# Where the taps, the input products and the residual loads stand in a fused convolution, Fourier and attention kernel

## The chip, the cores and the metric

The kernel runs on one core of a Trainium2 chip. The metric is device time in microseconds (us), the median of several runs of the whole kernel. PE is the matmul engine (TensorE), PEld its weight loads, DVE is VectorE, ACT is ScalarE, POOL is GpSimd and SP is SyncE, which issues the DMAs here.

## The reference, cut to what matters

```python
xr = jnp.einsum('bchw,oc->bohw', x, reduce_w) + reduce_b[:, None, None]          # 512 -> 256 channels
xr = lax.conv_general_dilated(xr, dw_w, (1, 1), 'SAME', feature_group_count=MID, ...)  # 3x3, depthwise
xr = relu(batch_norm(xr + dw_b))
fft_feat = jnp.fft.fft2(xr, norm='ortho')
qkv = fft_feat.reshape(Bsz, HEADS, MID // HEADS, HWn)
qn = qkv / norm(qkv)
attn = softmax((einsum('bhcn,bhdn->bhcd', qn, qn) * temperature).real)
out = ifft2(einsum('bhcd,bhdn->bhcn', attn, qkv.real)).real
g = sigmoid(relu(mean(xr) @ gate_w1.T + gate_b1) @ gate_w2.T + gate_b2)
fwm = jnp.fft.ifft2(fft_feat * jnp.fft.fft2(g * xr)).real
fused = jnp.concatenate([out, fwm], axis=1)
y = jnp.einsum('bchw,oc->bohw', fused, post_w) + post_b[:, None, None] + x       # 512 channels
```

x is 16 images of 512 channels by 64 x 64 pixels, float32.

## The kernel before, in words

The 16 images go one after the other through one loop body. Each engine has its own program, and in each of them the same list, made by `unit_order` (line 111), says in which order the units of work come. The first 15 images use the list with the units "A"; the last image uses the list without them (`order_last`), because "A" is work for the next image.

The units of an image: "T1" g transposes rows of the activated image `xr`, "D1" g is the row transform, "G" g the Gram matrix of the attention, "D2" g the forward column transform, "D3" g the inverse column transform, "W" folds the attention into the output weights, "D4" i is the inverse row transform of pixel chunk i (8 chunks of 512 pixels). The output product of a chunk comes in two halves of 256 output channels. "E0" and "E1" multiply the even part of the image (tiles `eh`, `el`) by `wah`, `wal`; "P0" and "P1" add the other branch (tiles `fxh`, `fxl`) in the same PSUM slot. "A" k is the product of chunk k of the next image's x with `reduce_w`. A product of float32 numbers is made as three products of rounded parts (names ending in h and l), so ACT writes the high part and DVE the low part of each operand.

PSUM has three slots of 128 x 1024 (`pslot`), taken in turn by all units that are not in `SLOT_FREE`. A unit on PE waits (`begin`) until the unit three places earlier in the list has been emptied by ACT or DVE. "E0" and "E1" use the slots of their "P0" and "P1", so "E1" of chunk i + 1 waits until DVE has emptied "P1" of chunk i.

What DVE does in the post phase, chunk by chunk: the low parts of "D4" (line 1113), which are called the lows here; the final sum of half 0 (line 1127, two instructions of 128 x 512), some taps, the final sum of half 1, some taps. A tap is one of the 64 steps per image of the depthwise convolution of the next image (line 961, one 128 x 1024 scalar-tensor-tensor). The convolution has four row blocks of 16 taps. `CONV_EARLY` gives the taps that come behind a unit ahead of the post phase, `CONV_PER_POST` those behind each of the 16 final sums. When a row block has all its taps, ACT makes its relu and its squares (`relu` and `squares`, lines 758 and 770) at the next "P" unit of its own list (`relu_at`); "T1" 0 of the next image waits for the relu of all four blocks.

For each half of a chunk ACT also turns the even part round (`turned`, lines 822 and 823), and POOL adds it to half of the residual x in `xs` (line 505). "P0" and "P1" on PE wait for the turned copy, the final sum waits for POOL's addition.

SP works through one list of its own: spectra are written to DRAM and read back in another layout between "D3" and "D4" (`write_columns`, `wait_written`, `read_tiles`), x of the next image is loaded in between (`next_x`), and `residual(0)` and `residual(1)` load x of this image for the final sums of chunks 0 and 1 into the two buffers of `xs`, as soon as chunks 6 and 7 of the next image's x have been split there. SP does not pass an instruction that waits.

Of the kernel before, what the change touches and what calls it, by code (L numbers as in the profile page):

```python
# [23 lines left out]
CONV_ROWS = 16  # L24
NCONV = S // CONV_ROWS
CONV_OPS = len(TAPS) * 2
CONV_EARLY = {("D2", 3): 3, ("D2", 4): 4, ("D2", 5): 4, ("D2", 6): 3, ("D2", 7): 2, ("A", 7): 4}
CONV_PER_POST = [4, 4] + [3] * 12 + [0, 0]
PSLOTS = 3
NST = 4  # L30
SLOT_FREE = ("G", "G2", "E0", "E1")
# [79 lines left out]
def unit_order(with_next):  # L111

    order = []

    def reduce_next(k):
        if with_next:
            order.append(("A", k))

    for g in range(NG):
        order.append(("T1", g))  # L120
        if g >= 3:
            order.append(("G", g - 3))
        if g >= 1:
            order.append(("D1", g - 1))
    order += [("G", 5), ("D1", 7), ("G", 6)]
    reduce_next(0)
    order += [("G", 7), ("CS", 0)]
    for g in range(7):
        order.append(("D2", g))
        if g == 0:  # L130
            order.append(("G2", 0))
        if g >= 1:
            order.append(("D3", g - 1))
        if g < 5:
            reduce_next(g + 1)
        if g == 6:
            order.append(("W", 0))
    order += [("D2", 7)]
    reduce_next(6)
    order += [("D3", 6), ("D3", 7)]  # L140
    reduce_next(7)
    order += [("E0", 0), ("D4", 0), ("E1", 0), ("P0", 0), ("P1", 0), ("D4", 1)]
    for i in range(1, NG):
        order += [("E0", i), ("E1", i)]
        if i + 1 < NG:
            order.append(("D4", i + 1))
        order += [("P0", i), ("P1", i)]
    return order


def build(nc, x, reduce_wt, dw, channel, bias_out, gate_w1t, gate_b1, gate_w2t, post_wt, fourier, signs, identity, out):
# [15 lines left out]
    with ExitStack() as ctx:  # L167
# [192 lines left out]
        def _(sp):  # L360
# [46 lines left out]
            def read_tiles(dst, src, g, full):  # L407
                sp.dma_start(dst[:, g % 2].rearrange("p (j c) -> p j c", j=4),
                             src[:, 4 * g:4 * g + 4, :]).then_inc(full[g % 2], 16)
# [9 lines left out]
            def batch(b, last, more):  # L419
                def next_x(k):  # L420

                    if not last:
                        wait_x_split(k - 2, b + 1)
                        load_x(b + 1, k)

                def residual(k):
                    if not last:
                        wait_x_split(NCH - 2 + k, b + 1)
                    for half in range(2):
                        load_res(b, k, half)  # L430

                if last:
                    for k in range(2):
                        residual(k)
                for g in range(NG):
                    write_rows(g, b, last)
                    if g == 3:
                        next_x(2)
                wait_written(32 * NG // NST, b)
                read_tiles(cols, columns, 0, cols_full)  # L440
                read_tiles(cols, columns, 1, cols_full)
                next_x(3)
                for g in range(NG):
                    if g >= 1:
                        write_columns(g - 1, b, last)
                    if g + 2 < NG:
                        wait_filled(sp, ("D2", g), b, last)
                        read_tiles(cols, columns, g + 2, cols_full)
                    if 4 <= g + 4 < NCH:
                        next_x(g + 4)  # L450
                    if g == 6 and not last:
                        residual(0)
                if not last:
                    residual(1)
                write_columns(NG - 1, b, last)
                wait_written(WR_PER, b)
                read_tiles(back, spectra, 0, back_full)
                read_tiles(back, spectra, 1, back_full)

                for k in range(NCH):  # L460
                    if k + 2 < NG:
                        wait_filled(sp, ("D4", k), b, last)
                        read_tiles(back, spectra, k + 2, back_full)
                    for half in range(2):
                        wait_emptied(sp, (f"P{half}", k), b, last)
                        for dst, src in halves(out, b, k, half, xs[:, k % 2]):
                            sp.dma_start(dst, src).then_inc(stored[half][k % 2], 16)

                        n = 2 * k + half - 1
                        if n >= 0 and n // 2 + 2 < NCH:  # L470
                            kb, hb = n // 2, n % 2
                            sp.wait_ge(stored[hb][kb % 2], stored_count(kb, b))
                            load_res(b, kb + 2, hb)
                for k in range(2):

                    for half in range(2):
                        sp.wait_ge(stored[half][k], stored_count(NCH - 2 + k, b))
                    if more:
                        load_x(b + 2, k)
# [705 lines left out]
```

## Time and profile before

| | before |
|---|---|
| median of 3 runs | 4017.98 us (4009.76 to 4020.56) |
| profiled execution | 4011.72 us, span 4009.5 us |
| PE busy | 3284.5 us (82%) |
| DVE busy | 2574.0 us (64%) |
| ACT busy | 2027.9 us (51%) |
| POOL busy | 375.3 us (9%) |
| DMA queue q1 | 53.6% of 16 engines |
| mean granted TensorE clock | 0.916 |

The shares are means over stages with different limits. The stretch from one image to the next is about 245.6 us (the copy on line 1025, once per image, first starts at 144.7 us and last at 3828.8 us, 15 images later). The span less 16 such images is what lies before the first image's spectra and behind the last image.

### The profile page before, as it was taken

What the parts mean: (1) busy time and instruction counts of PE and PEld (TensorE: products, weight loads), DVE (VectorE), ACT (ScalarE), POOL (GpSimd) and SP (SyncE); (2) the same over time, 40 slices, a digit from 0 to 9 for tenths busy, and PEclk for the clock granted to TensorE, in tenths of its full rate; (3) what the DMA queues carried; (4) which work ended last, traced back from release to release, by engine and by line L of the source; (5) the groups of instructions that cost most, each with busy time, mean ns of one, the idle gap of its engine ahead of it and who ended that gap; (6) DMA issues with size and microseconds to landing.
All of it is one profiled execution on the core that took longest, in us unless ns stands there. A gap on an engine that the chain in (4) does not pass through costs nothing.

```text
span 4009.5 us, 52501 instructions
## 1 busy us (share of the span) xinstructions
PE 3284.5 (82%) x17184; PEld 2442.1 (61%) x17184; DVE 2574.0 (64%) x3305; ACT 2027.9 (51%) x3267; POOL 375.3 (9%) x264
## 2 busy tenths in 40 slices
PE   4487978879788888878888788897888978889788
PEld 3356566565755657566575665756656566565647
DVE  5667565676656757566585666756567665676643
ACT  4553635546364563645537355373553745446352
POOL 0001010010100101001020110201001010010101
PEclk8798989989898998989989899998898989989899
DMA  3345645455554555646556464564555655456566
GB/s 127 91 157 174 189 151 181 152 180 186 160 185 153 175 188 158 192 145 184 174 163 195 147 190 155 178 188 147 175 168 174 189 158 183 148 179 187 160 178 195
DMA packets 539461, 677.52 MB, mean 169 GB/s; under 512 B 46944, under 2 KB 440320, under 8 KB 539136
## 3 DMA queue, kind: packets, MB, share of 16 engines
q1 hardware_dynamic: 539136, 673.46, 53.6%
q8 instruction: 171, 2.80, 0.3%
q14 instruction: 154, 1.26, 0.1%
HBM read 404.90 MB, written 268.44 MB: 168 GB/s over the span
## 4 chain that ended last, share of the span: by engine, by line
PE 42%; issue 19%; DVE 16%; ACT 12%; DMA 7%; SPq 2%; POOL 1%; DVEq 1%; ACTq 0%; POOLq 0%
PE pslot L520 28%; DVE xr L961 8%; PE pslot L715 7%; DVE xs L1127 4%; PE pslot L584 4%; ACT staged L849 2%; DMA columns_to_rows<-staged 2%; ACT pix L829 2%; PE pslot L602 2%; DMA cols<-rows_to_columns 2%; DMA rows_to_columns<-staged 2%; DMA pix<-columns_to_rows 1%; ACT half_sq L852 1%; POOL xs L505 1%; ACT eh L833 1%
## 5 line engine op out<-in xcount | busy, mean ns | idle before, releaser
L961 DVE SCALAR_TENSOR_TENSOR xr<-padded,dw_sb,xr 128x1024 f32<-128x1024 f32 x1024 | 1264.2, 1292 | 0.5
L505 POOL TENSOR_TENSOR xs<-xs,turned 128x512 f32<-128x512 f32 (+1 forms) x256 | 374.0, 1463 | 3625.2 <-ACT turned L823 3622.0
L520 PE MATMUL pslot<-eh,wah 128*128 128x256 f32 (+1 forms) x1152 | 374.3, 325 | 264.9 <-DVE xs L1127 209.1
L822 ACT ACTIVATE turned<-pslot 128x504 f32<-128x504 f32 (+1 forms) x256 | 146.6, 575 | 810.4 <-PE pslot L520 810.4
L1113 DVE SCALAR_TENSOR_TENSOR fxl<-pslot,gate,fxh 128x512 fp32r<-128x512 f32 x256 | 180.3, 746 | 555.0 <-ACT fxh L909 555.0
L948 DVE TENSOR_TENSOR fxl<-xs,fxh 128x1024 fp32r<-128x1024 f32 x256 | 308.2, 1222 | 316.7 <-ACT fxh L738 314.7
L520 PE MATMUL pslot<-fxh,wrh 128*128 128x512 f32 x1024 | 418.5, 409 | 22.7 <-DVE fxl L948 22.7
L520 PEld LDWEIGHTS pslot<-eh,wah 128*128 128x128 f32 x1152 | 255.2, 221 | 294.4 <-DVE xs L1127 228.2
L738 ACT ACTIVATE fxh<-xs 128x1024 fp32r<-128x1024 f32 x256 | 269.4, 1061 | 304.7 <-PE pslot L520 303.5
L520 PE MATMUL pslot<-fxh,pwh 128*128 128x512 f32 x1024 | 414.2, 405 | 1.7 <-DVE fxl L1113 1.2
L1127 DVE SCALAR_TENSOR_TENSOR xs<-pslot,po_b,xs 128x512 f32<-128x512 f32 x512 | 358.5, 743 | 76.8 <-PE pslot L520 68.7
L520 PE MATMUL pslot<-fxl,wrh 128*128 128x512 f32 x1024 | 405.2, 396 | 0.0
L520 PE MATMUL pslot<-fxh,wrl 128*128 128x512 f32 x1024 | 405.0, 396 | 0.0
L520 PE MATMUL pslot<-fxl,pwh 128*128 128x512 f32 x1024 | 404.5, 395 | 0.0
L520 PE MATMUL pslot<-fxh,pwl 128*128 128x512 f32 x1024 | 404.2, 395 | 0.0
L715 PE MATMUL pslot<-dft,pix 128*128 128x128 f32 x2048 | 315.6, 319 | 92.0 <-DMA pix<-columns_to_rows 92.0
L715 PEld LDWEIGHTS pslot<-dft,pix 128*128 128x128 f32 x2048 | 309.7, 238 | 95.2 <-DMA pix<-columns_to_rows 93.8
L520 PE MATMUL pslot<-el,wah 128*128 128x256 f32 (+1 forms) x1152 | 361.3, 315 | 0.0
L520 PE MATMUL pslot<-eh,wal 128*128 128x256 f32 (+1 forms) x1152 | 361.3, 316 | 0.0
L909 ACT ACTIVATE fxh<-pslot,gate 128x512 fp32r<-128x512 f32 x256 | 162.0, 684 | 297.7 <-PE pslot L715 297.7
L584 PE MATMUL pslot<-cols,dft 128*64 128x512 f32 x960 | 260.5, 627 | 33.0 <-DVE Z L1062 27.8
L668 PEld LDWEIGHTS pslot<-ident,xr 128*128 128x128 f32 x1024 | 138.1, 165 | 237.0 <-issue 144.6
(105 smaller groups left out, 5107.1 us busy)
## 6 DMA issues: line engine op xcount, KB each, us to landing
xs<-in_x SPq DMA_DIRECT2D x128, 1024.0 KB, 5.7
xs<-in_x SPq DMA_DIRECT2D x480, 256.0 KB, 3.2
out_y<-xs SPq DMA_DIRECT2D x480, 256.0 KB, 2.4
rows_to_columns<-staged SPq DMA_DIRECT2D x256, 256.0 KB, 3.5
cols<-rows_to_columns SPq DMA_DIRECT2D x128, 512.0 KB, 4.5
columns_to_rows<-staged SPq DMA_DIRECT2D x128, 512.0 KB, 3.3
pix<-columns_to_rows SPq DMA_DIRECT2D x128, 512.0 KB, 4.7
xs<-in_x SPq DMA_DIRECT2D x32, 192.0 KB, 3.4
```

The source lines that it names most:

```text
L505: nc.gpsimd.tensor_tensor(own, own, turned[:, half, :, 0:S * n], ALU.add).then_inc(even_in[half][i % 2], 1)
L520: mm = nc.tensor.matmul(dst, w[a], v[c], start=first and n == 0, stop=last and n == 2, skip_group_check=True)
L584: mm = nc.tensor.matmul(dst, dft[:, D2, made], src, start=True, stop=True, skip_group_check=True)
L668: mm = nc.tensor.transpose(pslot[:, k, C * n + P * t:C * n + P * (t + 1)], xr[:, t, r:r + 2, :].rearrange("p a w -> p (a w)"), ident[:])
L715: mm = nc.tensor.matmul(dst[:, :, n, :], back[:, i % 2, C * n + P * t:C * n + P * (t + 1)], m, start=(n == 0), stop=True, skip_group_check ...
L738: nc.scalar.activation(fxh[:, tiles, :], xs[:, k % 2, tiles, :], ACT.Copy).then_inc(x_high, 1)
L822: nc.scalar.activation(dst[:, :, 0:n, 1:S], src[:, :, 3:(3 - n if n < 4 else None):-1, S - 1:0:-1], ACT.Copy)
L909: a = nc.scalar.activation(fxh[:, CT * (i % 2) + t, :], pslot[:, k, CH * t:CH * (t + 1)], ACT.Copy, scale=gate[:, t:t + 1])
L948: nc.vector.tensor_tensor(fxl[:, tiles, :], xs[:, k % 2, tiles, :], fxh[:, tiles, :].bitcast(F32), ALU.subtract).then_inc(x_low, 1)
L961: nc.vector.scalar_tensor_tensor(out=conv_out(t, j), in0=conv_view(t, j, tap), scalar=dw_sb[:, t, tap:tap + 1], in1=conv_out(t, j), op0=AL ...
L1113: low = nc.vector.scalar_tensor_tensor(out=fxl[:, CT * (i % 2) + t, :], in0=pslot[:, k, CH * t:CH * (t + 1)], scalar=gate[:, t:t + 1], in1 ...
L1127: add = nc.vector.scalar_tensor_tensor(out=xs[:, i % 2, o, :], in0=pslot[:, k, CH * m:CH * (m + 1)], scalar=po_b[:, o:o + 1], in1=xs[:, i ...
```

## The change

Three things move, and no instruction is added or taken away. The taps get other places: 22 instead of 20 stand ahead of the post phase, and in the post phase one stands between the two final sums of a chunk and five behind them, where three and three stood (in chunk 0 one and two instead of four and four, in chunk 7 three between the sums instead of none). The units "A" 6 and "A" 7 come behind "D3" 7. On SP the residual loads come behind the first two reads of `back`.

```diff
-CONV_EARLY = {("D2", 3): 3, ("D2", 4): 4, ("D2", 5): 4, ("D2", 6): 3, ("D2", 7): 2, ("A", 7): 4}
-CONV_PER_POST = [4, 4] + [3] * 12 + [0, 0]
+CONV_EARLY = {("D2", 2): 2, ("D2", 3): 4, ("D2", 4): 4, ("D2", 5): 1, ("D2", 6): 1, ("A", 6): 5, ("A", 7): 5}
+CONV_PER_POST = [1, 2] + [1, 5] * 6 + [3, 0]
...
-    order += [("D2", 7)]
+    order += [("D2", 7), ("D3", 6), ("D3", 7)]
     reduce_next(6)
-    order += [("D3", 6), ("D3", 7)]
     reduce_next(7)
...
                     if 4 <= g + 4 < NCH:
                         next_x(g + 4)
-                    if g == 6 and not last:
-                        residual(0)
-                if not last:
-                    residual(1)
                 write_columns(NG - 1, b, last)
                 wait_written(WR_PER, b)
                 read_tiles(back, spectra, 0, back_full)
                 read_tiles(back, spectra, 1, back_full)
+                if not last:
+                    residual(0)
+                    residual(1)
```

DVE, from the final sum of half 0 of a middle chunk, before (line 1127 is the final sum, 961 a tap, 960 and 309 set up waits):

```order
L1127 SCALAR_TENSOR_TENSOR xs<-pslot,po_b,xs 128x512 x2
L960 REGISTER_ALU
L961 SCALAR_TENSOR_TENSOR xr<-padded,dw_sb,xr 128x1024
L960 REGISTER_ALU
L961 SCALAR_TENSOR_TENSOR xr<-padded,dw_sb,xr 128x1024
L960 REGISTER_ALU
L961 SCALAR_TENSOR_TENSOR xr<-padded,dw_sb,xr 128x1024
L309 REGISTER_ALU
L1127 SCALAR_TENSOR_TENSOR xs<-pslot,po_b,xs 128x512 x2
```

The same place now (the lines have moved up by two: 1125 is the final sum, 959 a tap):

```order
L1125 SCALAR_TENSOR_TENSOR xs<-pslot,po_b,xs 128x512 x2
L958 REGISTER_ALU
L959 SCALAR_TENSOR_TENSOR xr<-padded,dw_sb,xr 128x1024
L308 REGISTER_ALU
L1125 SCALAR_TENSOR_TENSOR xs<-pslot,po_b,xs 128x512 x2
```

Two of the three taps that stood ahead of the final sum of half 1 now stand behind it, where five follow.

SP, from the write of "D3" 6 to the reads for "D4", before (line 399 writes spectra, 387 loads the residual of chunk 1, 408 reads spectra back; the residual of chunk 0 stands ahead of the first row):

```order
L399 DMA columns_to_rows<-staged 128x4x256
L372 REGISTER_ALU
L387 ISA
L387 DMA xs<-in_x 128x2x256
L387 ISA
L387 DMA xs<-in_x 128x2x256
L387 ISA
L387 DMA xs<-in_x 128x2x256
L387 ISA
L387 DMA xs<-in_x 128x2x256
L314 REGISTER_ALU
L399 DMA columns_to_rows<-staged 128x4x256
```

The same place now:

```order
L398 DMA columns_to_rows<-staged 128x4x256 x2
L404 REGISTER_ALU
L407 DMA pix<-columns_to_rows 128x1024 x2
L371 REGISTER_ALU
L386 ISA
L386 DMA xs<-in_x 128x2x256
```

Both last writes now follow each other, the two reads come next, and all ten residual loads stand behind them.

## Rows read from the trace of the kernel before

**Rows 1.** The page, busy time by engine and three groups of PE instructions

```profile
PE 3284.5 (82%) x17184; PEld 2442.1 (61%) x17184; DVE 2574.0 (64%) x3305; ACT 2027.9 (51%) x3267; POOL 375.3 (9%) x264
L520 PE MATMUL pslot<-eh,wah 128*128 128x256 f32 (+1 forms) x1152 | 374.3, 325 | 264.9 <-DVE xs L1127 209.1
L715 PE MATMUL pslot<-dft,pix 128*128 128x128 f32 x2048 | 315.6, 319 | 92.0 <-DMA pix<-columns_to_rows 92.0
```

**Rows 2.** Busy time by stretch: window, length, engines, PEclk, DMA share, GB/s

```profile
1231.43:1264.13 32.70, 26.64 (x137) 20.50 (x137) 16.71 (x16) 13.97 (x18) 0.99 (x1) 0.90 0.45 143
1264.13:1286.39 22.26, 15.44 (x82) 13.86 (x81) 13.61 (x14) 8.48 (x20) 4.96 (x3) 0.77 0.31 96
1286.39:1300.62 14.23, 12.06 (x68) 10.76 (x66) 11.30 (x12) 2.60 (x6) 2.53 (x2) 0.88 0.51 157
1300.62:1313.29 12.67, 10.50 (x67) 9.21 (x66) 11.01 (x12) 7.94 (x18) 2.03 (x3) 1.00 0.53 172
3938.40:3991.80 53.40, 52.57 (x322) 46.07 (x321) 21.14 (x30) 13.00 (x31) 12.84 (x10) 1.00 0.75 237
```

**Rows 3.** Timeline of PE: start, length, instruction, idle before

```profile
1231.43 1.94 PE L584 MATMUL pslot<-cols,dft 128*64 128x512 f32 x8 [2.08 <-DVE Z L1062]
1242.70 0.50 PE L520 MATMUL pslot<-fxh,wrh 128*128 128x512 f32 x1
...
1257.32 3.78 PE L715 MATMUL pslot<-dft,pix 128*128 128x128 f32 x16 [6.06 <-DMA pix<-columns_to_rows]
...
1280.90 0.58 PE L520 MATMUL pslot<-eh,wah 128*128 128x256 f32 x1 [3.80 <-DVE fxl L1113]
...
1310.05 0.39 PE L520 MATMUL pslot<-eh,wah 128*128 128x256 f32 x1 [2.17 <-DVE xs L1127]
1311.59 1.95 PE L715 MATMUL pslot<-dft,pix 128*128 128x128 f32 x16
1313.29 0.48 PE L520 MATMUL pslot<-fxh,pwh 128*128 128x512 f32 x1
```

**Rows 4.** Timeline of SP and of ACT between "D3" 7 and "D4" 0

```profile
1245.16 2.51 SPq L387 DMA_DIRECT2D xs<-in_x  x4
1247.78 0.41 SPq L399 DMA_DIRECT2D columns_to_rows<-staged  x1
1243.52 1.92 ACT L897 ACTIVATE staged<-pslot 128x1024 f32<-128x1024 f32 x2
```

**Rows 5.** Timeline of DVE, chunks 0 and 3

```profile
1267.23 1.41 DVE L1127 SCALAR_TENSOR_TENSOR xs<-pslot,po_b,xs 128x512 f32<-128x512 f32 x2 [3.23 <-PE pslot L520]
1274.66 4.86 DVE L961 SCALAR_TENSOR_TENSOR xr<-padded,dw_sb,xr 128x1024 f32<-128x1024 f32 x4
1279.44 1.41 DVE L1113 SCALAR_TENSOR_TENSOR fxl<-pslot,gate,fxh 128x512 fp32r<-128x512 f32 x2
...
1314.87 1.41 DVE L1113 SCALAR_TENSOR_TENSOR fxl<-pslot,gate,fxh 128x512 fp32r<-128x512 f32 x2 [1.29 <-ACT fxh L909]
1316.37 1.41 DVE L1127 SCALAR_TENSOR_TENSOR xs<-pslot,po_b,xs 128x512 f32<-128x512 f32 x2
1317.70 3.67 DVE L961 SCALAR_TENSOR_TENSOR xr<-padded,dw_sb,xr 128x1024 f32<-128x1024 f32 x3
1321.29 1.40 DVE L1127 SCALAR_TENSOR_TENSOR xs<-pslot,po_b,xs 128x512 f32<-128x512 f32 x2
```

**Rows 6.** Timeline of POOL in chunk 1

```profile
1277.96 2.68 POOL L505 TENSOR_TENSOR xs<-xs,turned 128x512 f32<-128x512 f32 x1 [12.06 <-ACT turned L823]
```

**Rows 7.** Taps from 1112 to 1126 us: nanoseconds, least, median, most

```profile
L961 DVE SCALAR_TENSOR_TENSOR xr<-padded,dw_sb,xr x6: 1274/1278/2317, 1112.9 to 1121.2; 128x1024 f32<-128x1024 f32 x6
```

**Rows 8.** Timeline of ACT, relu of row blocks 2 and 3

```profile
1334.45 1.24 ACT L758 ACTIVATE xr<-xr,bn_b,bn_s 128x1024 f32<-128x1024 f32 x1 [5.36 <-DVE xr L961]
...
1340.01 0.57 ACT L822 ACTIVATE turned<-pslot 128x504 f32<-128x504 f32 x1
...
1368.49 1.24 ACT L758 ACTIVATE xr<-xr,bn_b,bn_s 128x1024 f32<-128x1024 f32 x1 [4.63 <-DVE xr L961]
```

## The prediction

> **What bounds the kernel now.** I read the page first, then the waits, then the timelines of one image, from 1231 to 1371 us. The page shows PE busy 82% and DVE 64% [rows 1], so PE carries the kernel, but with waits. The largest stands before the even products: 264.9 us, of which 209.1 us for DVE's final sums. The first read of the inverse row transform costs 92.0 us, 5.75 us in each of 16 images [rows 1]. The windows show where PE's clock goes: 0.77 in chunk 0 of the post phase, 0.88 in chunk 1 (14.23 us), and 1.00 in chunk 2 (12.67 us) [rows 2]; 0.77 and 0.88 are mixtures of the level 2.4 GHz with stretches at 1.2 GHz that begin behind waits of 2 to 6 us. The last image has no taps and no units "A"; its middle chunks take 53.40 / 5 = 10.68 us, PE busy 52.57 of 53.40 us [rows 2]. So taps cost PE 2 to 3.5 us per chunk, although DVE is itself not full.
>
> The chain in a middle chunk before: lows, final sum of half 0, three taps, final sum of half 1, then PE's E1 (it waited 2.17 us), D4, ACT's high part, lows [rows 3, 5]. DVE idles 1.29 us in one such chunk and PE 2.17 us: each waits for the other.
>
> **The change, stretch by stretch.** I count from starts in the same image. Only 15 images change, as the last uses its own list.
>
> Stretch A, from D2 7 (1231.43) to P0 of chunk 0 (1264.13): 32.70 us [rows 2, 3]. PE's own work up to D4 0 is 1257.32 - 6.06 - 1231.43 = 19.83 us. Of this, A7 and E0 0 are the last 1251.26 - 1242.70 = 8.56 us [rows 3]. Now D3 7 stands right behind D2 7 and D3 6, and must wait for DVE's product from D2 7: ACT's square and two DVE instructions against D3 6's 1.9 us of cover. I take 0.7 us of waiting; the bounds are 0 and 2.08, what D2 7 itself waited on such a product [rows 3]. PE is ready for D4 0 at 20.5.
>
> Is the data there? Before, ACT's copy of D3 7 ended at 1245.44, but SP had four residual loads in front and issued the write at 1247.78; D4 0 began 9.54 us later [rows 3, 4]. Now the copy is done about 1.1 us behind D3 7, at 20.5 - 8.56 - 5.7 (A6, of the same 24 matmuls as A7; of the 8.56 us I give E0 0 with its 24 shorter ones 2.9) + 1.1 = 7.3; the write goes at once and the data is there at about 17. So the DMA wait goes. The ten residual loads are issued behind the two reads, 2.51 / 4 = 0.63 us each [rows 4], 6.3 us in all: from about 13 to 19. The first addition that needs them comes behind E0 0, at 20 or later. If this cover failed, POOL and the first sum would be late by what is missing, 1 to 2 us.
>
> What is late next is DVE. A6 ends on PE at 20.5 - 8.56 = 11.95; the split of the second half of chunk 7 takes about 2.5 (an ACT and a DVE instruction of 128 x 1024, each about a tap), then ten taps follow without a pause. The pitch of a tap is (1321.29 - 1317.70) / 3 = 1.197 us, of a final sum 1.33 us, of the lows 1.50 us [rows 5]. Ten taps and the lows: 11.97 + 1.5, so P0 can start at 27.9, say 28.0. Before it was 32.70: gain 4.7 us. The bounds are 7.6 (DVE on time: D4 and E1 warm take 4.6, so P0 at 25.1) and 2.5 (D3 7 waits 2.08 and the loads are late by one addition).
>
> The taps added behind D2 2 delay the lows for A4 by about 1.8 us, since two taps stand ahead of them. I cost this at nothing: three taps fewer behind D2 5 and two fewer behind D2 6 give DVE back 6 us before D2 7, and PE waited 2.08 us there [rows 3]. Without that cover it costs 1.8 us.
>
> Stretch B, from P0 0 to P0 1: 22.26 us before [rows 2]. E0 of chunk 1 waited behind four taps for a final sum, E1 3.80 us behind four more for the lows, which came at 1279.44 [rows 3, 5]. Now: final sum 0 at 3.10 (1267.23 - 1264.13), half 1 is full 2.8 later, final sum 1 ends at 7.3, two taps 9.6, lows 11.0, E1 11.1, D4 at 12.6, P0 1 at 14.3. E1 and D4 take 1.54 and 1.70 at 1.00 clock and 1286.39 - 1280.90 = 5.49 together at the low level [rows 3]. The remaining wait of E1 is about 2 us, as long as one that is followed by either speed before, so the gain is between 5.7 and 7.9 us; I take 7.5, nearer to the warm row, since all of the stretch ahead is now warm.
>
> Stretch C, from P0 1 (1286.39) to the relu of row block 3 (1368.49): 82.10 us [rows 2, 8]; that relu lets the next image start. Now a middle chunk costs PE 10.68 at least, and DVE 1.50 + 1.33 + 1.20 + 1.33 + 5 x 1.197 = 11.34 without a pause. ACT's high part is ready at 3.9 (E1 starts) + 1.54 + 1.95 [rows 3] + 1.3 (ACT's two copies of 128 x 512, an estimate by DVE's two lows of 1.41) = 8.7 behind the final sum of half 0, and DVE reaches the lows at 9.8, so DVE is the bound and E1 waits 1.0 us instead of 2.17. Final sum 0 of chunk 1 at 3.1, of chunk 2 at 14.7, of chunks 3 to 6 every 11.34: 60.0. ACT's relu of block 1 now begins behind the single tap, and holds the next turned copy for 5.56 us (1334.45 to 1340.01 [rows 8]); P0 is late by 1.6, DVE by 0.9: 60.9. From there 1.33 + 1.2 + 1.33 + 5.99 + 1.33 + 3 x 1.2 = 14.8: relu at 75.7. This includes what the change takes back at the end: three taps now stand behind the first sum of chunk 7, where none stood. Bare gain 6.4 us.
>
> Against it stands POOL. E0 of the next chunk ends on PE about 3.0 us behind the final sum of half 0 (P0 and P1 fill from 7.2 on, minus one period of 11.34, plus 5.7 and 1.44), ACT turns it in 0.8, and so POOL's addition can begin at 3.9, in the very moment in which the five taps start. Before, an addition that came into a run of four taps took 2.68 us: it ended 1280.64, 1.12 behind the last tap (1274.66 + 4.86 = 1279.52) [rows 5, 6]. So the run went first. But once per image the addition went first, and one tap took 2,317 ns instead of 1,278 [rows 7], 1.04 us more. If POOL waits for five taps, it ends 1.1 behind them, just ahead of the sum that needs it. I take half of 1.04 in five chunks, 2.6 us, between 0 and two such delays per chunk, 10.4 us. Stretch C: 3.8 us.
>
> On this the Trainium skill (SBUF — State Buffer, section "SBUF: two separate sides") says that the pair of ports is locked by whichever instruction starts first, for that whole instruction, and that the other fully blocks. By that rule POOL would enter at the next boundary between two taps, not behind the run, and both additions of a chunk would cost DVE something; the row of 2.68 us speaks against it, the one of 2,317 ns for it. Its time is the second rival's.
>
> Sum: 4.7 + 7.5 + 3.8 = 16.0 us in each of 15 images, 240 us. The profiled execution took 4011.72 us, 6 us under the median of the runs and within their range: 4011.7 - 240 = 3772. **I predict 3772 us.** With each term's likely error its own range is 3740 to 3810.
>
> **Rival 1: everything is as in the bare sums.** POOL never gets ahead of the run and PE stays at 2.4 GHz. 4.7 + 7.9 + 6.4 = 19.0 us, 285 us: 3727 us. For it: in most chunks before, taps kept their 1,278 ns. Against it: the addition used to fall beside the final sum, and now falls at the taps' start.
>
> **Rival 2: POOL gets between the taps twice per chunk.** Then a chunk costs 11.34 + 2.08 = 13.4, the middle chunks give nothing (before 12.67 and 14.23), C is 6.4 - 10.4 = -4.0, and what stays is 4.7 + 7.5 - 4.0 = 8.2 us, 123 us: 3889 us. For it: DVE has no pause left in which POOL's work fits; against it: the 2.68 us row.
>
> **Rival 3, slower than before: every tap in the post phase pays what that one tap paid.** The run of five and POOL's additions would block each other all through, 42 x 1.04 = 43.7 us per image against bare gains of 19.0: +24.7 us, 370 us: 4382 us. It decides from 19.0 / 1.04, 18 of the 42 taps. The place is DVE's taps on line 959. Against it: POOL is busy only 375.3 us in all [rows 1], 23 us per image, so it can hardly delay taps for 43.7 us.
>
> **Rival 4: the gain sits in waits that only change their name**, for instance D4 0's wait for the DMA into P0's wait for the lows behind ten taps, and E1's wait into one for POOL. Less than 0.3%, 4010 us. The rows of the last image speak against it.
>
> **How the numbers follow.** Forecast 0.66, rival 1 0.16, rival 2 0.11, rival 3 0.04, rival 4 0.03. Range 3720 to 3875: it takes in rival 1 and most of the way to rival 2. About 0.3% is what a measurement of this kernel can tell from no change: faster 0.93, within it 0.03, slower 0.04.
>
> **What the profile after would show.** The wait of D4 0 for the DMA is gone, and P0 0 waits 2 to 3 us for the lows instead. E1's wait is about 1 us in chunks 2 to 6, and the chunks take 11.3 to 12 us. DVE is busy without a pause from chunk 1 to chunk 6. The mean clock is above 0.93. PE is done about 6 us before the relu that the next image's first transposes wait for. Taps with more than 2,000 ns: at most five per image. The prediction is wrong if chunks take over 12.7 us, if POOL's additions end behind the time at which the final sums could start, or if D4 0 still waits.

## The result and the profile after

The changed kernel takes 3883.8 us (median of 4 runs, 3882.7 to 3884.9) against 4016.2 us for the kernel before on the same chip (4009.8 to 4020.6): ratio 0.9678, 95% interval 0.9665 to 0.9691. The forecast was 3772 us with a range of 3720 to 3875. The sign was right; the gain is 132 us where 240 were forecast, and the time lies 9 us outside the range.

The page of the changed kernel, busy time by engine and groups of instructions (busy us, mean ns of one, idle before and its releaser):

```profile
PE 3209.3 (83%) x17184; PEld 2336.8 (60%) x17184; DVE 2676.3 (69%) x3305; ACT 2032.2 (52%) x3267; POOL 524.8 (14%) x264
L959 DVE SCALAR_TENSOR_TENSOR xr<-padded,dw_sb,xr 128x1024 f32<-128x1024 f32 x1024 | 1370.2, 1393 | 2.3
L503 POOL TENSOR_TENSOR xs<-xs,turned 128x512 f32<-128x512 f32 (+1 forms) x256 | 523.5, 2051 | 3347.9 <-ACT turned L821 3297.7
L518 PE MATMUL pslot<-fxh,wrh 128*128 128x512 f32 x1024 | 419.9, 410 | 49.8 <-DVE fxl L946 49.8
L518 PE MATMUL pslot<-fxh,pwh 128*128 128x512 f32 x1024 | 427.8, 418 | 76.1 <-DVE fxl L1111 54.5
L518 PE MATMUL pslot<-eh,wah 128*128 128x256 f32 (+1 forms) x1152 | 340.1, 295 | 125.0 <-DVE xs L1125 88.0
```

Against [rows 1], PE's wait before the even products fell from 264.9 to 125.0 us, and the 92.0 us for the DMA ahead of the inverse row transform are gone. But DVE and POOL, which do the same instructions as before, are busy for longer: DVE 2676.3 instead of 2574.0 us, POOL 524.8 instead of 375.3 us. DVE's longer time is in its taps, 1,393 ns each. The same group of the kernel before:

```profile
L961 DVE SCALAR_TENSOR_TENSOR xr<-padded,dw_sb,xr 128x1024 f32<-128x1024 f32 x1024 | 1264.2, 1292 | 0.5
```

1370.2 - 1264.2 = 106.0 us more for the same taps. Neither engine computes more. Whether DVE and POOL hold each other up is what e3 and e4 test.

How long one image takes is read from an instruction that comes once per image, the first copy of DVE behind the last relu. First and last start, in the kernel before, then after:

```profile
L1025 DVE COPY xr<-xr x16: 226/227/228, 144.7 to 3828.8; 128x128 f32<-128x128 f32 x16
```

```profile
L1023 DVE COPY xr<-xr x16: 226/227/228, 145.5 to 3701.1; 128x128 f32<-128x128 f32 x16
```

(3828.8 - 144.7) / 15 = 245.61 and (3701.1 - 145.5) / 15 = 237.04 us: a gain of 8.57 us per image, where 16.0 were forecast. Where an experiment has a "us per image" below, it is made in this way. They are means: single images of the changed kernel take from 232.3 to 239.2 us.

The windows of the changed kernel over the stretches of the prediction, in its fifth image: A, B, then three pieces of C (window, length, engines, PEclk, DMA share, GB/s). Behind them stand A and B of the ninth image:

```profile
1197.45:1225.47 28.02, 24.46 (x138) 18.25 (x137) 18.25 (x17) 18.14 (x25) 6.12 (x2) 1.00 0.58 188
1225.47:1241.30 15.83, 13.83 (x81) 12.15 (x81) 7.72 (x9) 5.57 (x15) 2.40 (x3) 0.89 0.43 134
...
1277.36:1290.55 13.19, 10.78 (x68) 9.13 (x66) 13.19 (x14) 2.60 (x6) 4.46 (x2) 1.00 0.61 192
1290.55:1301.80 11.25, 10.50 (x68) 9.19 (x66) 11.21 (x12) 8.03 (x18) 8.11 (x4) 1.00 0.74 241
1301.80:1323.66 21.86, 14.57 (x75) 11.69 (x73) 21.86 (x22) 2.60 (x7) 3.88 (x3) 0.96 0.39 123
...
2143.04:2172.55 29.51, 24.47 (x138) 18.25 (x137) 19.74 (x17) 19.48 (x29) 3.17 (x2) 0.99 0.55 179
2172.55:2189.61 17.06, 15.06 (x80) 13.06 (x81) 7.72 (x9) 4.22 (x12) 2.03 (x2) 0.82 0.39 124
```

In the fifth image A is 28.02 us against 32.70 [rows 2], to the tenth as forecast. B is 15.83 against 22.26, forecast 14.8. In C DVE is indeed busy almost without a pause, PE's clock is at 1.00 in the middle chunks, and still chunks take 11.25 and 13.19 us by turns. C is 1323.66 - 1241.30 = 82.36 us, 0.26 us longer than the 82.10 before, where 3.8 us less were forecast.

The fifth image is one of the better ones. In seven of the 15 images A is 29.5 us and in eight 28.0; B lies between 15.8 and 17.6. The means of the 15 images, read from the starts of the same instructions, are as follows, before and after: A 32.89 and 28.71, B 22.06 and 16.70, C 82.35 and 82.48 us. So A gives 4.2 us (forecast 4.7), B 5.4 (forecast 7.5) and C -0.1 (forecast 3.8). Together that is 9.4 us, and the image gains 8.57, so 0.8 us is lost outside of the three stretches. The two fifth images alone, 1371.85 - 1125.84 = 246.01 and 1326.25 - 1090.64 = 235.61 us long, differ by 10.40.

The loss in C stands in the timeline of DVE, chunks 1, 4, 5 and 6 of the fifth image (start, length, instruction; x5 is a run of five taps):

```profile
1244.38 1.41 DVE L1125 SCALAR_TENSOR_TENSOR xs<-pslot,po_b,xs 128x512 f32<-128x512 f32 x2
...
1248.51 8.12 DVE L959 SCALAR_TENSOR_TENSOR xr<-padded,dw_sb,xr 128x1024 f32<-128x1024 f32 x5
...
1257.87 1.39 DVE L1125 SCALAR_TENSOR_TENSOR xs<-pslot,po_b,xs 128x512 f32<-128x512 f32 x2
...
1287.17 6.06 DVE L959 SCALAR_TENSOR_TENSOR xr<-padded,dw_sb,xr 128x1024 f32<-128x1024 f32 x5
...
1298.43 8.12 DVE L959 SCALAR_TENSOR_TENSOR xr<-padded,dw_sb,xr 128x1024 f32<-128x1024 f32 x5
...
1311.63 7.09 DVE L959 SCALAR_TENSOR_TENSOR xr<-padded,dw_sb,xr 128x1024 f32<-128x1024 f32 x5
1318.64 1.40 DVE L1125 SCALAR_TENSOR_TENSOR xs<-pslot,po_b,xs 128x512 f32<-128x512 f32 x2
```

A run of five takes 6.06 us, 7.09 or 8.12. The timeline of POOL over the same stretch says what stands between:

```profile
1249.36 1.56 POOL L503 TENSOR_TENSOR xs<-xs,turned 128x512 f32<-128x512 f32 x1 [7.54 <-ACT turned L821]
1251.12 2.02 POOL L503 TENSOR_TENSOR xs<-xs,turned 128x512 f32<-128x512 f32 x1 [0.20 <-ACT turned L821]
...
1287.35 8.30 POOL L503 TENSOR_TENSOR xs<-xs,turned 128x512 f32<-128x512 f32 x2 [8.73 <-ACT turned L821]
1298.59 2.25 POOL L503 TENSOR_TENSOR xs<-xs,turned 128x512 f32<-128x512 f32 x1 [2.94 <-ACT turned L821]
```

Taps of chunk 1, then of chunk 4 (ns, least, median, most):

```profile
L959 DVE SCALAR_TENSOR_TENSOR xr<-padded,dw_sb,xr x5: 1272/1273/2309, 1248.5 to 1255.4; 128x1024 f32<-128x1024 f32 x5
...
L959 DVE SCALAR_TENSOR_TENSOR xr<-padded,dw_sb,xr x5: 1273/1276/1276, 1287.2 to 1292.0; 128x1024 f32<-128x1024 f32 x5
```

In chunk 1 both additions of POOL get in between two taps, and two taps are held 1.03 us each: 6.06 + 2 x 1.03 = 8.12. In chunk 4 POOL starts 0.18 us into the run and stands there until the run is over: its pair takes 8.30 us, and no tap is held. In chunk 5 it starts 0.16 us into the run and gets in after one tap. So an addition and a tap do not run side by side here, and the turn sometimes changes at the boundary between two taps and sometimes does not.

The fifth image holds seven taps: two each in chunks 1, 3 and 5, one in chunk 6. It is not the same in every image. The runs of chunks 4 and 5 in the tenth image, then the ten taps ahead of chunk 0 in the ninth:

```profile
2471.30 8.12 DVE L959 SCALAR_TENSOR_TENSOR xr<-padded,dw_sb,xr 128x1024 f32<-128x1024 f32 x5
2484.49 6.05 DVE L959 SCALAR_TENSOR_TENSOR xr<-padded,dw_sb,xr 128x1024 f32<-128x1024 f32 x5
...
2157.56 13.54 DVE L959 SCALAR_TENSOR_TENSOR xr<-padded,dw_sb,xr 128x1024 f32<-128x1024 f32 x10
```

In two of 15 images chunks 4 and 5 change places. In seven of 15 the ten taps take 13.5 us instead of 12.0, as both of POOL's additions for chunk 0 get in there; these are the images with A at 29.5 us. Taps over 2,000 ns number seven to ten per image, 121 in all, where the kernel before had one per image.

Outside the three stretches, PE waits ahead of the product of the next image's x behind D2 3, unit A 4. Timeline of PE, of the kernel before and then after (fifth image, with P0 of chunk 0 and the image's end; last the place of A 4 in the ninth image):

```profile
1202.24 0.50 PE L520 MATMUL pslot<-fxh,wrh 128*128 128x512 f32 x1
1208.03 0.65 PE L584 MATMUL pslot<-cols,dft 128*64 128x512 f32 x2
```

```profile
1167.21 0.50 PE L518 MATMUL pslot<-fxh,wrh 128*128 128x512 f32 x1 [1.82 <-DVE fxl L946]
1174.56 0.65 PE L582 MATMUL pslot<-cols,dft 128*64 128x512 f32 x2
...
1225.47 0.49 PE L518 MATMUL pslot<-fxh,pwh 128*128 128x512 f32 x1 [2.95 <-DVE fxl L1111]
...
1326.34 3.67 PE L666 MATMUL pslot<-ident,xr 128*128 128x128 f32 x16 [9.69 <-ACT xr L756]
...
2114.32 0.50 PE L518 MATMUL pslot<-fxh,wrh 128*128 128x512 f32 x1 [1.81 <-DVE fxl L946]
2120.11 1.94 PE L582 MATMUL pslot<-cols,dft 128*64 128x512 f32 x8
```

The wait is 1.82 us, by the two taps behind D2 2 (e2), and then in the fifth image the same 24 matmuls take 7.35 us up to the next start instead of 5.79. That is so in two of 15 images; in the other 13 they take 5.79 as before, as in the ninth. The wait alone is paid in all. Behind the longer wait of P0 of chunk 0 (the row with 2.95) PE is slow as well, as the window of P0 and P1 shows:

```profile
1225.47:1232.84 7.37, 7.37 (x26) 5.90 (x27) 2.60 (x3) 2.97 (x9) 0.37 (x1) 0.77 0.06 18
```

PE is busy all 7.37 us, with a granted clock of 0.77: part of it at 1.2 GHz, behind a wait of 2.95 us. This happens in every image: from the start of P0 to the first final sum it takes 5.0 us on the mean of the 15, where it took 3.1 before. At the image's end PE idles 9.69 us for the relu, where it idled 2.42 before: DVE is what bounds the post phase now.

### The profile page after: what moved, and what is told of

Read it like the earlier page. It is cut to its first block, busy times and chain, and to the rows that moved or that the text cites. A ratio compares the mean times of both kernels' runs of the same rounds, so it can differ in the third digit from the quotient of the medians.

```text
span 3881.3 us, 52487 instructions
## 1 busy us (share of the span) xinstructions
PE 3209.3 (83%) x17184; PEld 2336.8 (60%) x17184; DVE 2676.3 (69%) x3305; ACT 2032.2 (52%) x3267; POOL 524.8 (14%) x264
## 4 chain that ended last, share of the span: by engine, by line
issue 28%; PE 28%; DVE 24%; ACT 15%; DMA 4%; DVEq 1%; ACTq 0%; SPq 0%
PE pslot L518 20%; DVE xr L959 12%; DVE xs L1125 4%; DVE fxl L1111 3%; ACT staged L847 2%; PE pslot L600 2%; PE pslot L582 2%; ACT pix L827 2%; DMA cols<-rows_to_columns 2%; DMA rows_to_columns<-staged 2%; ACT xr L756 2%; DVE fxl L946 1%; ACT half_sq L850 1%; ACT half_sq L881 1%; PE pslot L713 1%
## 5 line engine op out<-in xcount | busy, mean ns | idle before, releaser
L959 DVE SCALAR_TENSOR_TENSOR xr<-padded,dw_sb,xr 128x1024 f32<-128x1024 f32 x1024 | 1370.2, 1393 | 2.3
L503 POOL TENSOR_TENSOR xs<-xs,turned 128x512 f32<-128x512 f32 (+1 forms) x256 | 523.5, 2051 | 3347.9 <-ACT turned L821 3297.7
L518 PE MATMUL pslot<-fxh,pwh 128*128 128x512 f32 x1024 | 427.8, 418 | 76.1 <-DVE fxl L1111 54.5
L518 PE MATMUL pslot<-fxh,wrh 128*128 128x512 f32 x1024 | 419.9, 410 | 49.8 <-DVE fxl L946 49.8
L518 PE MATMUL pslot<-eh,wah 128*128 128x256 f32 (+1 forms) x1152 | 340.1, 295 | 125.0 <-DVE xs L1125 88.0
L666 PE MATMUL pslot<-ident,xr 128*128 128x128 f32 x1024 | 173.3, 328 | 243.2 <-ACT xr L756 218.7
L756 ACT ACTIVATE xr<-xr,bn_b,bn_s 128x1024 f32<-128x1024 f32 x128 | 157.8, 1236 | 339.0 <-DVE xr L959 339.0
L518 PE MATMUL pslot<-el,wah 128*128 128x256 f32 (+1 forms) x1152 | 323.5, 282 | 0.0
L518 PE MATMUL pslot<-eh,wal 128*128 128x256 f32 (+1 forms) x1152 | 322.6, 283 | 0.0
L518 PEld LDWEIGHTS pslot<-eh,wah 128*128 128x128 f32 x1152 | 219.8, 191 | 168.5 <-DVE xs L1125 120.1
L600 PE MATMUL pslot<-Z,dft 64*128 64x512 f32 x960 | 271.0, 651 | 41.4 <-DVE Z L1060 41.4
L518 PEld LDWEIGHTS pslot<-fxh,wrh 128*128 128x128 f32 x1024 | 194.4, 190 | 147.2 <-issue 54.9
```

Of the source, the lines that this page charges most:

```text
L503: nc.gpsimd.tensor_tensor(own, own, turned[:, half, :, 0:S * n], ALU.add).then_inc(even_in[half][i % 2], 1)
L518: mm = nc.tensor.matmul(dst, w[a], v[c], start=first and n == 0, stop=last and n == 2, skip_group_check=True)
L600: mm = nc.tensor.matmul(dst, dft[own, (D3RE, D3IM)[part], :], src, start=(part == 0), stop=(part == 1), skip_group_check=True)
L666: mm = nc.tensor.transpose(pslot[:, k, C * n + P * t:C * n + P * (t + 1)], xr[:, t, r:r + 2, :].rearrange("p a w -> p (a w)"), ident[:])
L756: nc.scalar.activation(conv_out(t, j), conv_out(t, j), ACT.Relu, scale=bn_s[:, t:t + 1], bias=bn_b[:, t:t + 1], accum_out=sums[:, t, j:j + ...
L959: nc.vector.scalar_tensor_tensor(out=conv_out(t, j), in0=conv_view(t, j, tap), scalar=dw_sb[:, t, tap:tap + 1], in1=conv_out(t, j), op0=AL ...
```

## The experiments

Each is compared with the kernel before, run beside it. Unless noted, an edit is made to the changed kernel (237.04 us per image).

**What POOL's additions cost.** e3 shrinks them to 8 columns in the changed kernel, e4 does the same in the kernel before; both leave out most of that addition, so their output is not the right one.

```diff
-nc.gpsimd.tensor_tensor(own, own, turned[:, half, :, 0:S * n],
+nc.gpsimd.tensor_tensor(own[:, :, 0:8], own[:, :, 0:8], turned[:, half, :, 0:8],
```

> The changed kernel, with POOL's additions cut to 8 columns of their 192 or 256, so that most of the turned part is left out of the result. Theory L: as in the run with the later additions, taps at 1,278 ns throughout, 3770 to 3785 us. Rival C: 3884 us.

> The kernel before, with POOL's additions cut to the same 8 columns, so that most of the turned part is left out of the result. Theory L: before, only one tap per image was held up, so at most 1.04 us per image goes: 4000 to 4016 us. Rival: POOL's work costs about the same in both kernels, then this one gains 100 us as well.

e3: 3768.3 us, ratio 0.9385 (0.9369 to 0.9402); (3584.9 - 145.3) / 15 = 229.31, 7.7 us per image less. e4: 4002.2 us, ratio 0.9965 (0.9953 to 0.9978), 1 us per image. Taps of e3, then of e4:

```profile
L959 DVE SCALAR_TENSOR_TENSOR xr<-padded,dw_sb,xr 128x1024 f32<-128x1024 f32 x1024 | 1249.6, 1277 | 2.3
```

```profile
L961 DVE SCALAR_TENSOR_TENSOR xr<-padded,dw_sb,xr 128x1024 f32<-128x1024 f32 x1024 | 1248.4, 1276 | 0.5
```

No tap is over 2,000 ns in either. The kernel before lost one held tap per image, the changed one eight on the mean: (1370.2 - 1249.6) / 15 = 8.0 us of DVE's time per image. In e3 the final sums of half 0 run from 1216.07 (chunk 1) to 1283.32 (chunk 7), 67.25 us, where the prediction's bare count gives 70.75 - 3.1 = 67.65; in the changed kernel it is 1318.64 - 1244.38 = 74.26. That is 7.0 us for the seven taps held there. The count of DVE's work was right; POOL's interference is what came on top. e3 also lands at the forecast (3768 against 3772), but by luck: on the mean of its images A is 28.01, B 16.32 and C 75.36 us, so C gives 7.0 where 3.8 were forecast, and this covers what B (5.7 for 7.5) and the rest (-1.3) miss.

**A remedy, as a second test of the same theory.** e1 lets POOL wait until the run of five is done, so that its addition lies beside the lows and final sums, which read one operand from PSUM.

```diff
+if i >= 1 and not last:
+    pool.wait_ge(tapped, CONV_OPS * NCONV * (b + 1) + conv_before(2 * i))
...
```

> The changed kernel, with one wait more: in chunks 1 to 7 POOL begins its additions only when DVE has done the run of taps ahead of this chunk, so that they fall beside the lows and the final sum. Theory L (POOL's additions get in between two taps, and each that does costs DVE about 1.03 us; seven per image): the taps' mean goes from 1,393 ns to about 1,285, the middle chunks take 11.3 us, each image gains about 7 us: 3884 - 15 x 7 = 3780 us. Rival C (the alternate long chunks come from PE's clock or from the length of the run): nothing changes, or it gets slower by the late additions, 3884 to 3910 us.

3832.5 us, ratio 0.9545 (0.9529 to 0.9561), 232.90 us per image, -4.1. Groups and timelines of DVE and POOL in e1:

```profile
L962 DVE SCALAR_TENSOR_TENSOR xr<-padded,dw_sb,xr 128x1024 f32<-128x1024 f32 x1024 | 1258.8, 1285 | 2.3
L1128 DVE SCALAR_TENSOR_TENSOR xs<-pslot,po_b,xs 128x512 f32<-128x512 f32 x512 | 360.3, 745 | 151.0 <-PE pslot L521 103.0 <-POOL xs L505 46.4
...
1275.99 2.57 POOL L505 TENSOR_TENSOR xs<-xs,turned 128x512 f32<-128x512 f32 x2 [9.00 <-DVE xr L962]
1277.48 1.41 DVE L1128 SCALAR_TENSOR_TENSOR xs<-pslot,po_b,xs 128x512 f32<-128x512 f32 x2 [0.41 <-POOL xs L505]
...
1300.63 1.41 DVE L1128 SCALAR_TENSOR_TENSOR xs<-pslot,po_b,xs 128x512 f32<-128x512 f32 x2 [1.69 <-POOL xs L505]
```

In the runs of five no tap is held any more, and a pair of additions takes 2.57 us. (Six of the 15 images still hold two of the ten taps ahead of chunk 0, where POOL does not wait.) What the wait gives back is 46.4 us (3.1 per image) in which DVE's sums wait for POOL: 0.3 to 0.4 us in four middle chunks, 1.69 us in chunk 7, which has no lows to lie beside. The expectation of 3780 us had not counted this. 4.1 gained and 3.1 given back are 7.2 us, near the 7.7 of e3.

**The two taps behind D2 2.** e2 moves them behind D2 6.

```diff
-CONV_EARLY = {("D2", 2): 2, ("D2", 3): 4, ("D2", 4): 4, ("D2", 5): 1, ("D2", 6): 1, ...
+CONV_EARLY = {("D2", 3): 4, ("D2", 4): 4, ("D2", 5): 1, ("D2", 6): 3, ...
```

> The changed kernel with the two taps behind D2 2 put behind D2 6 instead (three there), all other places kept. Theory S (the two taps delay the lows for unit A 4, PE waits 1.82 us for them and then runs A 4 at the low clock, 7.42 us instead of 5.86, and this is not given back later): 2 to 3 us per image, 3840 to 3854 us. Rival G (the delay is absorbed at D2 7, as I had predicted): 3884 us, within 0.3%.

3848.8 us, ratio 0.9589 (0.9561 to 0.9618), 234.53 us per image, -2.5. PE's group in e2:

```profile
L518 PE MATMUL pslot<-fxh,wrh 128*128 128x512 f32 x1024 | 418.7, 409 | 22.4 <-DVE fxl L946 22.4
```

The wait is gone in 15 images (49.8 - 22.4 = 27.4, about 15 x 1.82). The image gains 0.7 us more than the wait was long. The slower matmuls behind it account for 2 x 1.56 / 15 = 0.2 of this, as they came in two images. Another 0.7 lies between D2 6 and D2 7, 8.32 us on the mean instead of 8.98: a product there runs slowly (3.61 us instead of 1.99) in ten images of the changed kernel and in four of e2. Elsewhere 0.3 us is lost.

**Taps that make P0 of chunk 0 wait.** e10 puts four taps behind D2 7 and leaves six, not ten, ahead of the lows.

```diff
-... ("A", 6): 5, ("A", 7): 5}
+... ("D2", 7): 4, ("A", 6): 3, ("A", 7): 3}
```

> The changed kernel with four of the ten taps that stand between A 6 and D4 0 put behind D2 7, where DVE idles 6.2 us. Theory W (P0 of chunk 0 waits 2.95 us for the lows, and PE then runs it at the low clock, 7.4 us instead of 5.9: this is why the stretch from there gave less than forecast): 4 us per image, 3825 us, and the first P0 product takes 5.9 us. Rival (the stretch is bound further on, at E1's wait for the lows of chunk 1 and by the held taps): 1 to 2 us, 3855 to 3870 us.

3806.3 us, ratio 0.9485 (0.9469 to 0.95), 231.77 us per image, -5.3. P0 of chunk 0 starts after 0.35 us; window over P0 and P1 in e10, and the group:

```profile
1200.19:1206.04 5.85, 5.84 (x26) 4.78 (x27) 2.60 (x3) 5.58 (x14) 1.02 (x1) 1.00 0.08 25
...
L518 PE MATMUL pslot<-fxh,pwh 128*128 128x512 f32 x1024 | 414.8, 405 | 26.8 <-ACT turned L821 21.6 <-DVE fxl L1111 5.3
```

5.85 us at a granted clock of 1.00 against 7.37 at 0.77: the wait of 2.95 us had cost another 1.52 us behind it. On the mean of the 15 images A is 25.43 us, 3.3 less, for the wait for the lows and the taps held in the ten (54.5 - 5.3 = 49.2 us in all), and B is 15.13, 1.6 less: 4.9 of the 5.3 us.

**The halves of the change alone.** e5 is the kernel before with the new tables of taps; e6 is the changed kernel with the old tables; e7 is the changed kernel with the residual loads at their old place ahead of the last write.

```diff
 # e5, against the kernel before
-CONV_EARLY = {("D2", 3): 3, ("D2", 4): 4, ("D2", 5): 4, ("D2", 6): 3, ("D2", 7): 2, ("A", 7): 4}
-CONV_PER_POST = [4, 4] + [3] * 12 + [0, 0]
+CONV_EARLY = {("D2", 2): 2, ("D2", 3): 4, ("D2", 4): 4, ("D2", 5): 1, ("D2", 6): 1, ("A", 6): 5, ("A", 7): 5}
+CONV_PER_POST = [1, 2] + [1, 5] * 6 + [3, 0]
 # e6 has the same four lines the other way round, against the changed kernel
 # e7, in SP's list, against the changed kernel
+                    if g == 6 and not last:
+                        residual(0)
+                if not last:
+                    residual(1)
                 write_columns(NG - 1, b, last)
...
-                if not last:
-                    residual(0)
-                    residual(1)
```

> The kernel before with the two new tables of taps alone; A 6, D3 and the residual loads stay where they were. My sum by stretches gives: A (D2 7 to the first P0) unchanged, as ten taps lie in DVE's idle time of 15.85 us; B -6.4 us; C about 0 with POOL's additions between the taps; +2 to +3 for the taps behind D2 2. Together -4 us per image: 4016 - 60 = 3956 us. Rival: the order and the tables need each other (with D4 0 still late, the taps cost nothing and all of B and C comes), then it is near 3890.

> The changed kernel with the two old tables of taps: only A 6, A 7 and the residual loads are moved. The data for D4 0 is in time and DVE has only six taps between A 6 and D4 0, so stretch A gives its upper bound of 7.6 us; B, C and the rest as before: 4016 - 15 x 7.6 = 3902 us. Rival: D3 7's new wait behind D2 7 and a slow clock behind it take half of it, 3950 us.

> The changed kernel with both residual calls back at their old places on SP, A 6 and A 7 still behind D3 7. Then the write of D3 7 is queued behind residual(1), which waits for the split of chunk 7 behind A 6. My reading: the write goes about 16.5 us after the start of D2 7 instead of 7.3, the data is there at 26 instead of 17, D4 0 waits 6 us and PE is cold: 5 to 8 us per image, 3960 to 4000 us. Rival (DVE's ten taps set P0's start anyway, at 28 us): only 1 to 2 us per image, 3900 to 3915 us.

e5: 3920.2 us, ratio 0.9759 (0.9739 to 0.9778). e6: 3952.8 us, ratio 0.9842 (0.982 to 0.9865). e7: 3924.3 us, ratio 0.9773 (0.9753 to 0.9794). The group of the inverse row transform in e5, e6 and e7, and the even products in e6:

```profile
L715 PE MATMUL pslot<-dft,pix 128*128 128x128 f32 x2048 | 281.8, 297 | 93.3 <-DMA pix<-columns_to_rows 93.3
```

```profile
L713 PE MATMUL pslot<-dft,pix 128*128 128x128 f32 x2048 | 294.6, 305 | 4.7 <-DMA pix<-columns_to_rows 4.7
L518 PE MATMUL pslot<-eh,wah 128*128 128x256 f32 (+1 forms) x1152 | 370.4, 322 | 270.4 <-DVE xs L1125 209.0 <-DVE fxl L1111 61.4
```

```profile
L714 PE MATMUL pslot<-dft,pix 128*128 128x128 f32 x2048 | 281.1, 296 | 90.4 <-DMA pix<-columns_to_rows 90.4
```

The tables alone give 96 us and leave the DMA wait; the order alone removes it and gives 64 us, with the waits for DVE as they were. I had expected 60 us for the first (3956) and 114 for the second (3902), and missed both. Together they give 132, not 160: what PE no longer waits for the DMA, it waits in part for DVE, which has ten taps to do there. e7 shows the same from the other side. Its DMA wait is back with 5.7 us per image, but the image is only 2.5 us longer. On the mean A is 4.5 us longer: 5.7 of waiting for the DMA, less the 3.4 that P0 no longer waits for the lows; the other 2.2 I put down to matmuls that run slower behind the DMA wait (those of D4 have 296 ns on the mean instead of 279), which no run separates. B is 1.9 us shorter, as P0 no longer follows its wait. I had expected 5 to 8 us. e7 also shows that with the residual loads at their old place the move of A 6 and A 7 removes none of the DMA wait. No run moves the residual loads alone, so what the new place of A 6 and A 7 adds to theirs is not shown.

**All remedies together.** e8 has new tables and a wait for POOL. No taps stand behind D2 2, five behind D2 7, seven instead of ten behind A 6 and A 7; there is one less in chunk 0 and one less in chunk 7. POOL's wait ends one tap earlier than in e1 and is left out in chunk 7.

```diff
-CONV_EARLY = {("D2", 2): 2, ("D2", 3): 4, ("D2", 4): 4, ("D2", 5): 1, ("D2", 6): 1, ("A", 6): 5, ("A", 7): 5}
-CONV_PER_POST = [1, 2] + [1, 5] * 6 + [3, 0]
+CONV_EARLY = {("D2", 3): 4, ("A", 4): 2, ("D2", 4): 2, ("D2", 5): 1, ("D2", 6): 3, ("D2", 7): 5, ("A", 6): 4, ("A", 7): 3}
+CONV_PER_POST = [1, 1] + [1, 5] * 6 + [2, 0]
+if 1 <= i < 7 and not last:
+    pool.wait_ge(tapped, CONV_OPS * NCONV * (b + 1) + conv_before(2 * i) - 1)
...
```

> The changed kernel with three things: POOL waits in chunks 1 to 6 for the last tap but one of the run ahead; no taps behind D2 2, five behind D2 7 (DVE idles 6.2 us there), two behind A 4, three behind D2 6, four and three behind A 6 and A 7, 24 ahead of the post phase; one and one in chunk 0, two in chunk 7. From the profiles: no wait at A 4 (-2.5 us per image), chunks of 11.35 us (-7), no wait of P0 0 for the lows and no cold product behind it (-4), one tap less in the last chunk and one less in chunk 0 (-2): 15.5 us per image, 3884 - 230 = 3654 us. If the three overlap by a third: 3730 us. Rival: POOL's wait moves the additions onto the final sums and gives half of its gain back as in the run with the plain wait, 3700 us.

> The combined version without POOL's wait, the new tables of taps alone. If POOL's part is what it was in the changed kernel (theory L: about 6 held taps per image in the post phase, each 1.03 us), it loses 5 to 7 us per image against the combined version, 3690 to 3715 us, with a taps' mean of 1,380 ns or more. Rival: another phase between PE and DVE brings the additions to another place in the run, and the wait is worth under 3 us per image, below 3657 us.

e8: 3611.8 us, ratio 0.8997 (0.8979 to 0.9015), 218.79 us per image. e9, which is e8 without POOL's wait: 3693.3 us, ratio 0.9204 (0.9189 to 0.9219). Page and taps of e8, then taps of e9:

```profile
PE 3137.9 (87%) x17184; PEld 2301.6 (64%) x17184; DVE 2588.5 (72%) x3305; ACT 2034.7 (56%) x3267; POOL 410.2 (11%) x264
L962 DVE SCALAR_TENSOR_TENSOR xr<-padded,dw_sb,xr 128x1024 f32<-128x1024 f32 x1024 | 1282.5, 1308 | 0.5
```

```profile
L959 DVE SCALAR_TENSOR_TENSOR xr<-padded,dw_sb,xr 128x1024 f32<-128x1024 f32 x1024 | 1358.7, 1380 | 0.5
```

One wait on an engine that is 11% busy is worth 82 us, 4.9 us per image. e9 holds seven taps in every image and e8 two, both in the run of chunk 6, ahead of chunk 7, where POOL does not wait: five taps of 1.03 us are 5.2 us. e8 is 10.0% under the kernel before and 7% under the changed one. Of its 18.3 us per image against the changed kernel, 3.3 lie in A, 3.0 in B, 7.3 in C and 4.6 outside of them, by the means of the 15 images; no run parts them by edit. I had expected 3654 us.

**Two variants of e8.** e11 spreads the taps of a chunk as two and four; e12 moves one tap from the last post step to A 7.

```diff
 # e11
-CONV_PER_POST = [1, 1] + [1, 5] * 6 + [2, 0]
+CONV_PER_POST = [1, 1] + [2, 4] * 6 + [2, 0]
 # e12
-... ("A", 6): 4, ("A", 7): 3}
-CONV_PER_POST = [1, 1] + [1, 5] * 6 + [2, 0]
+... ("A", 6): 4, ("A", 7): 4}
+CONV_PER_POST = [1, 1] + [1, 5] * 6 + [1, 0]
```

> The combined version with two taps between the final sums of chunks 1 to 6 and four behind them. DVE's sum per chunk is the same, 11.34 us; the second final sum ends 1.2 us later, E1 waits longer, but PE still has the first half of 1 us of slack that DVE leaves it. Reading A (DVE alone is the bound): same as the combined version, 3600 to 3625 us. Reading B (the second sum holds PE, PE's chain of E1, D4 and ACT's high part reaches DVE's lows late): 0.3 to 1.2 us per chunk, 2 to 7 per image, 3640 to 3715 us.

> The combined version with one tap moved from the last chunk to A 7 (25 ahead of the post phase). The relu that the next image waits for comes 1.2 us earlier, and the lows of chunk 0 have no slack left: if DVE still reaches them in time, 1.2 us per image, 3594 us; if not, P0 of chunk 0 is as much later, no change, 3612 us.

e11: 3637.3 us, ratio 0.9063 (0.9048 to 0.9079). A second tap between the halves delays the final sum that PE's E1 waits for. Group of e8, then of e11:

```profile
L521 PE MATMUL pslot<-eh,wah 128*128 128x256 f32 (+1 forms) x1152 | 334.5, 290 | 66.3 <-DVE xs L1128 43.3 <-DVE fxl L1114 22.0
...
L521 PE MATMUL pslot<-eh,wah 128*128 128x256 f32 (+1 forms) x1152 | 334.5, 290 | 96.0 <-DVE xs L1128 74.0 <-DVE fxl L1114 21.9
```

The wait for the final sums grows from 43.3 to 74.0 us, 2 us per image. The tap between the halves is thus dear and the one behind them cheap, which is what the change trades on. e12: 3608.3 us, ratio 0.9001 (0.8979 to 0.9023), no difference from e8. With one tap less at the end of an image C is 1.2 us shorter on the mean; with one more ahead of chunk 0 A and B are 0.5 us longer, and another 0.4 us is lost ahead of D2 7, which was not traced.

## Why the prediction was wrong, point by point

- **Stretch C: the step that failed is POOL's price, a term of the sum with the wrong size.** The bare gain of 6.4 us held: DVE's sequence takes 67.25 us in e3 where it was counted at 67.65. The addition's start at the beginning of the five taps was forecast rightly too. Its price was sized at 2.6 us and is about 7 (e3: 7.7 us per image, 7.0 of them between the sums of chunks 1 and 7; e1 comes to 7.2 with what its wait gives back; e9 against e8, 4.9 us for five taps of seven). So C gave -0.1 us on the mean instead of 3.8, the largest part of the 7.4 us that each image lacks. I took the row of 2.68 us [rows 6] for the rule, and the held tap [rows 7] for the exception, and multiplied by one half. That row bears less than I read from it: the addition began at 1277.96, 3.3 us into a run of four taps from 1274.66 [rows 5], and was passed over at one boundary alone. POOL got in at a boundary between taps in chunks 1, 3, 5 and 6 of the image shown.
- **Stretch B: 2.1 us too much on the mean (5.4 for 7.5).** I had argued that P0 and what follows would run warm, "since all of the stretch ahead is now warm". But the wait of 2.95 us that I had myself put ahead of P0 was followed by P0 and P1 in 7.37 us instead of 5.85 (e10).
- **The taps behind D2 2: costed at nothing, in fact 2.5 us (e2).** The cover that I named was PE's wait at D2 7. That wait is gone in the changed kernel, but it covers only half. On the mean the way from the D2 ahead of A 4 to the next one grew from 9.58 to 11.67 us, and the way from D2 6 to D2 7 fell from 10.03 to 8.98. The 2.1 us are the 1.8 that I gave as the cost without cover and, in the two images whose matmuls ran slowly behind the wait, 1.6 more. And the cover does not hang on these taps: e2 has it too and is 2.5 us faster.
- **Bound, and stretch A: right in the main.** It is 28.02 us against 28.0 forecast in eight of 15 images, and 29.5 in the seven in which POOL gets in between the ten taps; the mean gain is 4.2 us for 4.7. The wait of D4 0 for the DMA is gone (e6: 4.7 us left of 92.0), and P0 waits 2.95 us for the lows instead, both as written. What is missed is that the ten taps in a row were an avoidable cost (e10).
- **Rival 2 was nearest: 3889 us forecast, 3884 measured.** Its mechanism, two taps held per chunk and C at a loss, is what happened in three of six chunks (8.12 us per run); its sum was right by chance, since it priced more held taps (10.4 us) and none of the other losses. Chunks over 12.7 us and more than five taps over 2,000 ns per image were marks by which the prediction would be wrong, and they appeared: 13.2 and 13.5 us (1257.87 - 1244.38), and seven to ten taps. The rival had a chance of 0.11, and the range stopped at 3875, short of it. With two rows that contradict each other, one of which is the whole of a rival, the range ought to have held the rival.
- The Trainium skill (SBUF — State Buffer, section "SBUF: two separate sides") has the pair of ports taken for a whole instruction by the one that starts first. Where POOL gets in, the trace agrees: a tap of 2,309 ns behind an addition, 1,273 otherwise. What I drew from it, that POOL enters at the next boundary between two taps, does not hold in chunk 4, where an addition stood 0.18 us into a run and five taps went by ahead of it.
- Rival 3, every tap held, and rival 4, no gain, are excluded by the times. Rival 1, the bare sums, is near to e3 in C alone.

What stays open: why an addition that comes 0.18 us into a run waits all of it out in chunk 4, and gets in after one tap when it comes 0.16 us into it in chunk 5. The offset does not decide it. In chunks 4 and 5, 13 of 15 images behave as the fifth does; in the other two an addition that stands 0.17 us into the run of chunk 4 gets in, and the one of chunk 5 waits the run out. No run told what decides it. Nor was it traced why the same wait of PE is followed by slow matmuls in some images and not in others.

## What to carry to other kernels

Where a little-used POOL and a dense run of DVE instructions with both operands in SBUF meet, read each one's mean duration before and after a move, and give POOL a wait that puts its work beside DVE instructions that read PSUM: here that was worth 82 us of 3693. A wait of 2 or 3 us on PE is to be costed with what may run behind it at the lower clock, here between nothing and 1.6 us on top. Work that makes another engine late is best spread where that engine has slack, not stacked ahead of the one instruction that PE waits for. A sum made from one image is to be checked against the mean of all: here the fifth image gained 10.4 us and the mean was 8.57. When two rows of a trace contradict each other and the kernel is about to do more of what they show, take both for the range.

## What the runs showed of the hardware

- POOL's 128 x 512 addition takes 1.27 to 1.29 us beside DVE work that reads PSUM. Among taps it is on record with 1.33 to 2.25 us when it gets in, and with as long as the run if it doesn't (8.30 us for two). A tap that it holds takes 2.31 instead of 1.27 us.
- A wait of PE of 1.82 us was followed by 24 matmuls in 7.35 instead of 5.79 us in two images, and in 5.79 us in 13. One of 2.95 us was followed by P0 and P1 in 7.37 instead of 5.85. In the kernel before a wait of 2.17 us was followed by a product at full speed [rows 3]: the wait's length alone does not tell.
